# Small products moved to even key tiles in a long cross attention, and heads exchanged over the array's quarters in a short one

## The chip, the cores and the metric

One Trainium2 chip, one core. The metric is the device time of one launch in microseconds (us), the median of several runs. The program is written by hand for five engines that run in parallel and meet at semaphores: TensorE (PE in the profile, with its weight loads as PEld), VectorE (DVE), ScalarE (ACT), GpSimd (POOL), and the sync engine (SP), which issues the transfers.

## The reference, cut to what matters

A decoder of two layers on x of 32 batches x 56 rows x 128. Each layer adds three parts to x: a self attention, a cross attention and an expert layer. The two cross attentions are what the change touches:

```python
# L0: 16 heads of 64, keys 0..55 matter, as the causal mask hides the rest
q = (query @ Wq + bq); k = (ctx @ Wk + bk); v = (ctx @ Wv + bv)
attn = softmax(q k^T / 8 + causal)
out = (attn v) @ Wo + bo
# L1: 16 heads of 8, all 1500 keys, rotary positions, no mask
q, k = rope(x @ Wq.T), rope(ctx @ Wk.T)
out = (softmax(q k^T / sqrt(8)) (ctx @ Wv.T)) @ Wo.T
```

## The kernel before, in words

Six stages follow one another: L0 attention, L0 cross attention, L0 experts, L1 attention, L1 cross attention, L1 experts. Each engine has its own list of instructions, in order; `w.wait_ge` puts a semaphore wait into it. PSUM is `ps`, eight banks of 128 x 512. `free[bank]` holds the mark that says when a bank may be written again.

**Short cross attention (`l0_xattn`, lines 511 to 817).** A loop over 16 tiles t of two batches (b = 0, 1). One iteration's order on TensorE is in `pe` (lines 664 to 684): `scores(t)`, `turn(t-1)`, `queries(t+2)`, `apply(t-1)`, `keys(t+2)`, `project(t-1)`, `values(t+1)`, a transpose of the next norm, and in between some early products of the expert stage (`early`). Heads go in pairs 2c + r, c = 0..7, r = 0, 1. The halves of the partitions carry r for the inputs. `scores` (line 611) multiplies head half r of batch b: rows 64r of the array, output partitions 64b, bank r. Its result goes through maximum, subtraction, exponential, sum, reciprocal and division (VectorE, ScalarE, POOL) in `E`, which `turn` transposes to `PT`: now partitions 64r hold the keys of head r, and columns 64b the queries of batch b. `values` (line 584) puts head half r at partitions 64r of `V`. `apply` (line 641) multiplies the two: rows 64r of the array and output partitions 64r, for b = 0 and 1 next to each other in the columns; four head pairs g fill one of the banks 6 and 7, and each g is announced alone (`applied`, twice per tile), so ScalarE's copy to `CT` (line 774) and `project` (line 656) follow by halves. `values` writes banks 6 and 7 as well.

**Long cross attention (`l1_xattn`, lines 1625 to 2303).** 32 batches b, 12 key tiles kt of 128 keys each; n = 12b + kt is a step. `order()` (line 1789) yields one list of steps, and each engine walks the whole list and does its part of each step (`pe_step`, `dve_step`, `act_step`, `pool_step`, `sp_step`). A step n holds:

- `score`: 8 products of 112 columns into two banks (line 2034). ScalarE exponentiates them in two halves of 448 columns into `Pb` (line 2206).
- `peak`: two products of 500 columns into two of the banks 4 to 7 (line 2010), a part of the maximum for the batch after; VectorE reduces them (line 2127).
- at odd n, two `apply` steps, n-3 and n-2: 8 products each into bank 3 (line 2050).
- what `side(b)[kt]` names. The singles are `keys` (kt 6, 8, 10; two instructions of 500 columns, line 1987) and `values` (kt 0, 2, 4; eight of 128 columns, line 1996), whose results ScalarE copies out. The small products are `full` (kt 9, line 2019: completes the queries of b+1 with their shift; VectorE adds, line 2139), `fold` (kt 5, line 2059: transposes the sums of b-1; VectorE divides, line 2147 to 2151), `turn` (kt 11, line 2065: transposes back; ScalarE copies), and for odd b `out` (kt 1, line 2071: output product; VectorE adds to x) and `finish` (kt 7: transpose of the next norm; ScalarE copies); once `query` (batch 2, kt 3). All of them have odd kt, and `order()` puts them between the two applies. The other steps (`high`, `low`, `blend`, `mask`, `shift`, `halve`, `rest`, transfers) stand after them. `blend` on VectorE (line 2120) stands at kt 7, 9 and 11.

Banks are handed out in lines 1849 to 1861, in the list's order: peaks alternate between banks 4, 5 and 6, 7; `score` takes two and every single or small product one bank of a ring of three, 0, 1, 2 (from the end of batch 30 on of seven). An allocation waits, through `free`, for the one that held that bank before: a score half for its exponential, a single for ScalarE's copy, `full`, `fold` and `out` for VectorE.

## Time and profile before

| what | value |
|---|---|
| median of 3 runs | 1420.91 us (1417.23 to 1422.62) |
| the profiled execution's own time | 1424.63 us |
| its span, first to last instruction | 1422.8 us |
| mean granted TensorE clock | 0.942 |
| PE busy / DVE busy / ACT busy / POOL busy | 1272.9 / 1062.3 / 799.4 / 837.7 us |

The span is the time from the first to the last instruction of the profiled execution; its own time has what lies around it as well. Busy times of engines overlap. In a timeline row "[0.49 <-PE ps L2034]" means that the engine stood idle 0.49 us before it and that line 2034 on PE ended that. One `f32` product is issued as two instructions, each with its weight load.

### The profile page before, as it was taken

What the parts mean: (1) busy time and instruction counts of PE and PEld (TensorE: products, weight loads), DVE (VectorE), ACT (ScalarE), POOL (GpSimd) and SP (SyncE); (2) the same over time, 40 slices, a digit from 0 to 9 for tenths busy, and PEclk for the clock granted to TensorE, in tenths of its full rate; (3) what the DMA queues carried; (4) which work ended last, traced back from release to release, by engine and by line L of the source; (5) the groups of instructions that cost most, each with busy time, mean ns of one, the idle gap of its engine ahead of it and who ended that gap; (6) DMA issues with size and microseconds to landing.
All of it is one profiled execution on the core that took longest, in us unless ns stands there. A gap on an engine that the chain in (4) does not pass through costs nothing.

```text
span 1422.8 us, 41872 instructions
## 1 busy us (share of the span) xinstructions
PE 1272.9 (89%) x17134; PEld 881.7 (62%) x17134; DVE 1062.3 (75%) x1817; ACT 799.4 (56%) x1760; POOL 837.7 (59%) x839
## 2 busy tenths in 40 slices
PE   6787999999697899668999999999999999868977
PEld 4556877768694566434556655666666656546956
DVE  6795676756376888686878898888988997853635
ACT  2441334336363234136768888888887887646521
POOL 6575332252366666468767877787778776642042
PEclk9887999999799799979999999999999999989989
DMA  5000800004321503375776666566656654442111
GB/s 137 1 2 28 279 2 2 7 26 141 113 73 36 84 1 77 83 150 126 140 156 138 116 148 143 133 123 141 146 129 118 147 139 99 106 134 71 45 41 45
DMA packets 84847, 136.15 MB, mean 96 GB/s; under 512 B 19809, under 2 KB 68322, under 8 KB 81314
## 3 DMA queue, kind: packets, MB, share of 16 engines
q1 hardware_dynamic: 80946, 125.87, 38.3%
q0 software_dynamic: 3712, 7.61, 1.8%
q8 instruction: 137, 2.24, 0.8%
q14 instruction: 52, 0.43, 0.1%
HBM read 98.38 MB, written 40.76 MB: 98 GB/s over the span
## 4 chain that ended last, share of the span: by engine, by line
PE 46%; DVE 4%; ACT 4%; issue 2%; another core or an unknown queue 2%; DMA 1%; POOL 1%; DVEq 0%; ACTq 0%; SPq 0%; POOLq 0%
PE ps L2050 11%; PE ps L2034 7%; PE ps L1987 7%; PE ps L1996 5%; PE ps L2010 5%; ACT ARENA L2206 3%; PE ps L2512 2%; PE ps L2476 2%; DVE ARENA L2127 2%; PE ps L2059 1%; PE ps L2523 1%; PE ps L2486 1%; PE ps L2019 1%; DMA ARENA<-key_parts 1%
## 5 line engine op out<-in xcount | busy, mean ns | idle before, releaser
L2127 DVE TENSOR_REDUCE ARENA<-ps 112x2 f32<-112x1000 f32 x384 | 454.9, 1196 | 92.6 <-PE ps L2010 83.1
L2206 ACT ACTIVATE ARENA<-ps 128x448 f32<-128x448 f32 (+1 forms) x768 | 376.5, 547 | 96.6 <-PE ps L2034 87.7
L2255 POOL TENSOR_TENSOR ARENA<-ARENA 64x500 f32<-64x500 f32 x192 | 219.4, 1143 | 34.4 <-ACT ARENA L2184 10.8
L2050 PE MATMUL ps<-ARENA 128*17 128x112 f32 x6144 | 217.0, 267 | 3.5 <-issue 3.5
L2034 PEld LDWEIGHTS ps<-ARENA 64*128 64x128 bf16 (+1 forms) x3072 | 88.8, 97 | 142.7 <-ACT ARENA L2206 88.1
L2050 PEld LDWEIGHTS ps<-ARENA 128*17 128x17 f32 x6144 | 132.7, 98 | 63.9 <-issue 54.3
L2034 PE MATMUL ps<-ARENA 64*128 64x112 bf16 (+1 forms) x3072 | 147.5, 215 | 25.0 <-ACT ARENA L2206 18.5
L2010 PE MATMUL ps<-ARENA 64*112 64x500 bf16 x768 | 152.9, 390 | 12.1 <-DVE ARENA L2127 8.9
L131 POOL TENSOR_TENSOR rs<-rs,mhalf 128x1 f32<-128x1 f32 x96 | 73.1, 763 | 128.0 <-DVE rs L126 127.7
L2261 POOL TENSOR_TENSOR ARENA<-ARENA 128x500 f32<-128x500 f32 x96 | 134.7, 1403 | 8.5 <-DVE ARENA L2120 1.1
L2266 POOL TENSOR_TENSOR ARENA<-ARENA 128x500 bf16<-128x500 f32 x96 | 103.2, 1087 | 40.3 <-ACT ARENA L2190 40.3
L1996 PE MATMUL ps<-ARENA 128*128 128x128 f32 (+1 forms) x768 | 111.4, 289 | 1.7 <-ACT ARENA L2206 1.0
L1996 PEld LDWEIGHTS ps<-ARENA 128*128 128x128 f32 (+1 forms) x768 | 94.1, 191 | 25.6 <-issue 21.0
L1987 PE MATMUL ps<-ARENA 128*128 128x500 f32 x192 | 108.1, 646 | 1.4 <-DVE ARENA L2101 0.9
L2120 DVE TENSOR_TENSOR ARENA<-ARENA 128x500 f32<-128x500 f32 x96 | 84.2, 878 | 0.0
L2184 ACT COPY ARENA<-ps 128x500 f32<-128x500 f32 x96 | 55.3, 577 | 48.7 <-PE ps L1987 39.9
L2197 ACT COPY ARENA<-ps 128x512 f32<-128x512 f32 x96 | 56.5, 588 | 30.8 <-PE ps L1996 30.8
L160 ACT COPY XT<-ps 128x128 f32<-128x128 f32 x96 | 25.6, 271 | 83.4 <-PE ps L155 82.2
L800 POOL TENSOR_TENSOR ARENA<-ARENA 128x896 f32<-128x896 f32 x16 | 27.0, 1688 | 75.5 <-DVE ARENA L729 75.5
L1276 ACT ACTIVATE ARENA<-ps,ARENA 128x128 f32<-128x128 f32 x168 | 47.7, 373 | 36.8 <-PE ps L986 26.2
L2190 ACT CAST ARENA<-ARENA 128x500 bf16<-128x500 f32 x96 | 59.6, 620 | 14.6 <-POOL ARENA L2261 13.4
L2010 PEld LDWEIGHTS ps<-ARENA 64*112 64x112 bf16 x768 | 53.4, 131 | 20.5 <-DVE ARENA L2127 16.1
(331 smaller groups left out, 2367.3 us busy)
## 6 DMA issues: line engine op xcount, KB each, us to landing
ARENA<-key_parts SPq DMA_DIRECT2D x192, 187.5 KB, 5.1
ARENA<-in_ctxT SPq DMA_DIRECT2D x96, 250.0 KB, 3.5
key_parts<-ARENA SPq DMA_DIRECT2D x64, 375.0 KB, 3.7
slots<-in_c_blank SPq DMA_DIRECT2D x2, 1472.0 KB, 12.5
results<-ARENA SPq DMA_DIRECT2D x42, 64.0 KB
last_slots<-in_c_blank SPq DMA_DIRECT2D x1, 2144.0 KB, 12.7
ARENA<-in_L_ffn_W SPq DMA_DIRECT2D x1, 2048.0 KB, 8.6
ARENA<-in_L_ffn_W SPq DMA_DIRECT2D x4, 512.0 KB, 9.8
```

Of the source, the lines that this page charges most:

```text
L131: e.tensor_tensor(rs[:, t:t + 1], rs[:, t:t + 1], mhalf[:, 0:1], ALU.pow).then_inc(ln(INV, k, t)[0], 1)
L1987: e.matmul(ps[:, b1, 0:500], wk, C[b % 3][:, 500 * ch:500 * ch + 500], start=True, stop=True) \
L1996: m = e.matmul(ps[0:ROWS[kt], b1, 128 * k:128 * k + 128], C[b % 3][:, KT * kt:KT * kt + ROWS[kt]], wv, start=True, stop=True)
L2010: m = e.matmul(ps[0:112, b1 + h, 0:500], Q0[r, b % 3, g].rearrange("p j s -> p (j s)"), KS[b % 4][r, g, 500 * ch:500 * ch + 500], start=Tr ...
L2034: m = e.matmul(ps[0:ROWS[kt], b1[h], 112 * g:112 * g + 112], KS[b % 4][r, g, KT * kt:KT * kt + ROWS[kt]], Q1[r, b % 2, 112 * g:112 * g + 112],
L2050: m = e.matmul(ps[32 * c:32 * c + 17, 3, 112 * u:112 * u + 112], V[b % 3][0:ROWS[kt], kt, x, :], Pb[0:ROWS[kt], n % NP_, 112 * x:112 * x + ...
L2120: e.tensor_tensor(T1[:, n % 3, :], T0[:, n % 2, :], cos[:, 500 * ch:500 * ch + 500], ALU.mult) \
L2127: e.tensor_reduce(mxp[0:112, b % 2, 2 * g:2 * g + 2, ch], ps[0:112, b1:b1 + 2, 0:500], AX, ALU.max) \
L2206: e.activation(Pb[0:ROWS[kt], n % NP_, 448 * h:448 * h + 448], ps[0:ROWS[kt], b1[h], 0:448], ACT.Exp, bias=0.0, scale=1.0).then_inc(exped. ...
L2255: e.tensor_tensor(T2[r:r + 64, :], T0[64 - r:128 - r, n % 2, :], sin[64 - r:128 - r, sl], ALU.mult) \
L2261: e.tensor_tensor(T1[:, n % 3, :], T1[:, n % 3, :], T2, ALU.add).then_inc(k_sum.sem, 1)
L2266: e.tensor_tensor(Kl[:, sl], T1[:, (3 * b + ch) % 3, :], Kh[:, sl], ALU.subtract).then_inc(k_lo.sem, 1)
```

## The change: what it does

In the short attention the head of half r goes to half r ^ b: for the second batch of a tile the two heads of a pair change places, in the scores' banks and in `V`. `apply` writes output partitions 64 (r ^ b), one bank per batch b instead of one per four head pairs, signals once per tile, and the copies to `CT` go by batch. `project` waits for both copies.

In the long attention every small product moves to an even kt: `full` 9 to 10, `fold` 5 to 4, `turn` 11 to 6, `out` 1 to 0, `finish` 7 to 8, `query` 3 to 2. On all engines but VectorE it stands behind the peak and ahead of applies and singles; on VectorE, whose list is made with `order("dve")`, it stands behind the score and ahead of the peak. The banks are still handed out by `order()` without an argument.

```diff
--- before.py
+++ after.py
@@ -543,7 +543,7 @@
             scored, maxed, shifted, exped = (signal(n, 16) for n in ("scored", "maxed", "shifted", "exped"))
             summed, inverted, divided = signal("summed", 16), signal("inverted", 16), signal("divided", 16)
             turned, p_cp = signal("turned", 32), signal("p_cp", 32)
-            applied, c_cp = signal("applied", 32), signal("c_cp", 32)
+            applied, c_cp = signal("applied", 16), signal("c_cp", 32)
             projected, joined, added = signal("projected", 16), signal("joined", 16), signal("added", 16)
 
             def load(e, w):
@@ -586,7 +586,7 @@
                 for b in range(2):
                     w.wait_ge(*free[V_BANK + b])
                     for r in range(2):
-                        m = e.matmul(ps[64 * r:64 * r + 56, V_BANK + b, :], ck[:, 2 * t + b, :], wr[:, r],
+                        m = e.matmul(ps[64 * r:64 * r + 56, V_BANK + b, :], ck[:, 2 * t + b, :], wr[:, r ^ b],
                                      start=True, stop=True)
                     m.then_inc(v_mm.sem, 1)
                     free[V_BANK + b] = v_cp(2 * t + b + 1)
@@ -623,7 +623,7 @@
                             n = 56 * (2 * (t % 2) + b)
                             for r in range(2):
                                 rows = slice(64 * r, 64 * r + 64)
-                                m = e.matmul(ps[64 * b:64 * b + 56, r, 56 * c:56 * c + 56], qT[rows, i, c % 4, n:n + 56],
+                                m = e.matmul(ps[64 * b:64 * b + 56, r ^ b, 56 * c:56 * c + 56], qT[rows, i, c % 4, n:n + 56],
                                              kT[rows, i, c % 4, n:n + 56], start=False, stop=True, skip_group_check=True)
                     m.then_inc(scored.sem, 1)
                     free[0] = free[1] = shifted(t + 1)
@@ -640,23 +640,24 @@
 
                 def apply(t):
                     w.wait_ge(*v_cp(2 * t + 2))
-                    for g in range(2):
-                        w.wait_ge(*free[C_BANK + g])
-                        w.wait_ge(*p_cp(2 * t + g + 1))
-                        for c in range(4 * g, 4 * g + 4):
-                            for b in range(2):
-                                for r in range(2):
-                                    n = 128 * (c % 4) + 64 * b
-                                    m = e.matmul(ps[64 * r:64 * r + 64, C_BANK + g, n:n + 64],
-                                                 V[64 * r:64 * r + 56, t % 2, b, 64 * c:64 * c + 64],
-                                                 PT[64 * r:64 * r + 56, c, 64 * b:64 * b + 64], start=True, stop=True)
-                        m.then_inc(applied.sem, 1)
-                        free[C_BANK + g] = c_cp(2 * t + g + 1)
+                    for b in range(2):
+                        w.wait_ge(*free[C_BANK + b])
+                    for c in range(8):
+                        w.wait_ge(*p_cp(2 * t + c // 4 + 1))
+                        for b in range(2):
+                            for r in range(2):
+                                o = 64 * (r ^ b)
+                                m = e.matmul(ps[o:o + 64, C_BANK + b, 64 * c:64 * c + 64],
+                                             V[64 * r:64 * r + 56, t % 2, b, 64 * c:64 * c + 64],
+                                             PT[64 * r:64 * r + 56, c, 64 * b:64 * b + 64], start=True, stop=True)
+                    m.then_inc(applied.sem, 1)
+                    for b in range(2):
+                        free[C_BANK + b] = c_cp(2 * t + b + 1)
 
                 def project(t):
                     w.wait_ge(*free[O_BANK])
                     for c in range(8):
-                        w.wait_ge(*c_cp(2 * t + c // 4 + 1))
+                        w.wait_ge(*c_cp(2 * t + 2))
                         m = e.matmul(ps[:, O_BANK, 0:128], CT[:, c, :], wo[:, c, :], start=(c == 0), stop=(c == 7))
                     m.then_inc(projected.sem, 1)
                     free[O_BANK] = joined(t + 1)
@@ -741,7 +742,7 @@
 
             def act_values(e, w, t):
                 if t >= 2:
-                    w.wait_ge(*applied(2 * t - 2))
+                    w.wait_ge(*applied(t - 1))
                 for b in range(2):
                     w.wait_ge(*v_mm(2 * t + b + 1))
                     e.copy(V[0:120, t % 2, b, :], ps[0:120, V_BANK + b, :]).then_inc(v_cp.sem, 1)
@@ -757,7 +758,7 @@
                     if 1 <= t <= NT:
                         for g in range(2):
                             if t >= 2:
-                                w.wait_ge(*applied(2 * t - 2))
+                                w.wait_ge(*applied(t - 1))
                             w.wait_ge(*turned(2 * t - 1 + g))
                             e.copy(PT[:, 4 * g:4 * g + 4, :], ps[:, T_BANK + g, :].rearrange("p (k n) -> p k n", k=4)) \
                                 .then_inc(p_cp.sem, 1)
@@ -767,11 +768,11 @@
                             .then_inc(exped.sem, 1)
                     early(e, w, t, "exped")
                     if 1 <= t <= NT:
-                        for g in range(2):
+                        for b in range(2):
                             if t >= 2:
                                 w.wait_ge(*projected(t - 1))
-                            w.wait_ge(*applied(2 * t - 1 + g))
-                            e.copy(CT[:, 4 * g:4 * g + 4, :], ps[:, C_BANK + g, :].rearrange("p (c n) -> p c n", c=4)) \
+                            w.wait_ge(*applied(t))
+                            e.copy(CT[:, :, 64 * b:64 * b + 64], ps[:, C_BANK + b, :].rearrange("p (c n) -> p c n", c=8)) \
                                 .then_inc(c_cp.sem, 1)
                     if t + 1 < NT:
                         act_values(e, w, t + 1)
@@ -1701,7 +1702,7 @@
                 if b + 3 < B:
                     f[6].append(("mask", b + 3))
                 if b + 1 < B:
-                    f[9].append(("full", b + 1))
+                    f[10].append(("full", b + 1))
                 if b + 3 < B and b >= 2:
                     f[0].append(("low", b + 3, 0))
                 if b + 3 < B and b:
@@ -1731,13 +1732,13 @@
                     f[6].append(("shift", b + 1))
                     f[7][:0] = [("halve", b + 1), ("rest", b + 1)]
                 if b >= 1:
-                    f[5].append(("fold", b - 1))
-                    f[11].append(("turn", b - 1))
+                    f[4].append(("fold", b - 1))
+                    f[6].append(("turn", b - 1))
                 if b >= 3 and b % 2:
-                    for kt, step in ((1, "out"), (3, "norm"), (6, "scale"), (7, "finish")):
+                    for kt, step in ((0, "out"), (3, "norm"), (6, "scale"), (8, "finish")):
                         f[kt].append((step, (b - 3) // 2))
                 if b == 2:
-                    f[3].append(("query", 3))
+                    f[2].append(("query", 3))
                 if b and b + 2 < B:
                     for i in (4, 5):
                         f[i - 4].append(("stack", b + 2, i))
@@ -1786,7 +1787,7 @@
                     f[10].append(("turn_slots", 1))
                 return f
 
-            def order():
+            def order(engine=None):
                 yield from (("clear", 0), ("mask", 0), ("mask", 1), ("keys", 2, 0), ("keys", 2, 1))
                 for k in range(12):
                     yield ("peak", 0, k)
@@ -1805,21 +1806,24 @@
                     yield ("peak", 1, k)
                 for n in range(B * NK + 2):
                     b, kt = divmod(n, NK)
+                    steps = side(b)[kt] if n < B * NK else []
+                    small = [x for x in steps if x[0] in ("full", "fold", "turn", "out", "finish", "query")]
+                    singles = [x for x in steps if x[0] in ("keys", "values")]
                     if n < B * NK:
                         yield ("score", b, kt)
+                        if engine == "dve":
+                            yield from small
                         if kt < 6 and b + 1 < B:
                             yield ("peak", b + 1, 6 + kt)
                         if kt >= 6 and b + 2 < B:
                             yield ("peak", b + 2, kt - 6)
-                    steps = side(b)[kt] if n < B * NK else []
-                    short = [x for x in steps if kt % 2 and x[0] in ("full", "fold", "turn", "out", "finish", "query")]
+                        if engine != "dve":
+                            yield from small
                     if n >= 3 and n % 2:
                         yield ("apply", *divmod(n - 3, NK))
-                        yield from short
                         yield ("apply", *divmod(n - 2, NK))
-                    singles = [x for x in steps if x[0] in ("keys", "values")]
                     yield from singles
-                    yield from [x for x in steps if x not in short and x not in singles]
+                    yield from [x for x in steps if x not in small and x not in singles]
                     if n >= 3 and kt == 1:
                         yield ("own", b - 1)
                     if n == B * NK:
@@ -2165,7 +2169,7 @@
 
             def dve(e, w):
                 w.wait_ge(*c1_in(len(loads)))
-                for step in order():
+                for step in order("dve"):
                     dve_step(e, w, step)
 
             def early_dve(e, w, t):
```

## Rows read from the trace of the kernel before

**Rows 1.** The page's chain that ended last, share of the span by engine.

```profile
PE 46%; DVE 4%; ACT 4%; issue 2%; another core or an unknown queue 2%; DMA 1%; POOL 1%; DVEq 0%; ACTq 0%; SPq 0%; POOLq 0%
```

**Rows 2.** Windows of the two stages; start:end, us, busy (instructions): PE, PEld, DVE, ACT, POOL; clock; DMA; GB/s.

```profile
137.00:332.00 195.00, 187.78 (x2862) 149.38 (x2861) 129.97 (x221) 79.56 (x140) 69.11 (x67) 0.98 0.23 70
727.00:1183.00 456.00, 451.19 (x7926) 279.94 (x7916) 401.94 (x504) 372.30 (x818) 354.51 (x324) 1.00 0.62 134
```

**Rows 3.** Timeline, short attention: start us, duration us, engine, line, operation, out<-in, count [idle<-releaser].

```profile
150.07 2.08 PE L650 MATMUL ps<-ARENA 56*64 56x64 f32 x64
...
151.27 0.58 ACT L774 COPY ARENA<-ps 128x512 f32<-128x512 f32 x1 [0.40 <-PE ps L650]
...
152.09 1.78 PE L579 MATMUL ps<-ARENA 128*128 128x224 f32 x8
152.20 0.59 ACT L774 COPY ARENA<-ps 128x512 f32<-128x512 f32 x1 [0.35 <-PE ps L650]
...
153.70 1.95 PE L660 MATMUL ps<-ARENA 128*128 128x128 f32 x16
...
157.93 1.05 PE L626 MATMUL ps<-ARENA 64*56 64x56 f32 x64
```

**Rows 4.** Timeline, two late iterations of the short attention.

```profile
283.28 0.39 PE L650 MATMUL ps<-ARENA 56*64 56x64 f32 x6 [0.41 <-issue]
...
321.57 2.02 PE L660 MATMUL ps<-ARENA 128*128 128x128 f32 x16 [0.49 <-ACT ARENA L774]
```

**Rows 5.** Timeline, long attention: an even step, an odd one, the next score.

```profile
898.78 0.37 PE L2034 MATMUL ps<-ARENA 64*128 64x112 bf16 x8
...
899.25 0.98 ACT L2206 ACTIVATE ARENA<-ps 128x448 f32<-128x448 f32 x2 [0.49 <-PE ps L2034]
...
899.29 1.11 PE L1987 MATMUL ps<-ARENA 128*128 128x500 f32 x2
...
900.34 0.24 PEld L2034 LDWEIGHTS ps<-ARENA 64*128 64x128 bf16 x8 [0.75 <-ACT ARENA L2206]
900.37 0.37 PE L2034 MATMUL ps<-ARENA 64*128 64x112 bf16 x8
...
900.88 0.96 PE L2050 MATMUL ps<-ARENA 128*17 128x112 f32 x32
...
901.78 0.37 PE L2034 MATMUL ps<-ARENA 64*128 64x112 bf16 x8
```

**Rows 6.** Groups by line, long attention, 727 to 1183 us: busy us, mean ns | idle before.

```profile
L2127 DVE TENSOR_REDUCE ARENA<-ps 112x2 f32<-112x1000 f32 x270 | 320.5, 1196 | 51.7 <-PE ps L2010 48.1
L2206 ACT ACTIVATE ARENA<-ps 128x448 f32<-128x448 f32 x493 | 242.6, 547 | 45.8 <-PE ps L2034 45.4
```

**Rows 7.** Timeline, odd steps with turn, fold and full, each with its next score.

```profile
886.96 0.40 PE L2034 MATMUL ps<-ARENA 64*92 64x112 bf16 x8
...
888.73 0.37 PE L2034 MATMUL ps<-ARENA 64*128 64x112 bf16 x8
...
896.69 0.37 PE L2034 MATMUL ps<-ARENA 64*128 64x112 bf16 x8
...
897.72 0.62 PE L2059 MATMUL ps<-ident,ARENA 128*56 128x128 f32 x4
...
903.37 0.37 PE L2034 MATMUL ps<-ARENA 64*128 64x112 bf16 x8
...
904.39 0.37 PE L2019 MATMUL ps<-ARENA 112*128 112x112 bf16 x4
...
905.21 0.37 PE L2034 MATMUL ps<-ARENA 64*128 64x112 bf16 x8
```

**Rows 8.** Timeline, first score of batch 16, 17 and 18.

```profile
969.64 0.37 PE L2034 MATMUL ps<-ARENA 64*128 64x112 bf16 x8
...
989.49 0.37 PE L2034 MATMUL ps<-ARENA 64*128 64x112 bf16 x8
...
1009.94 0.37 PE L2034 MATMUL ps<-ARENA 64*128 64x112 bf16 x8
```

## The prediction

> **What bounds the kernel now.** I read the chain of waits first: TensorE holds 46% of the span and no other engine over 4% [rows 1]. Then the windows of the two stages that the diff touches [rows 2]. In the short attention (L0, 137 to 332 us) TensorE is busy 187.78 of 195 us, in the steady part of the long one (L1, 727 to 1183 us) 451.19 of 456; both run at a granted clock of 0.98 to 1.00. Busy here does not mean indispensable, so the timelines decide where a shorter or longer product moves the end. The long stage repeats exactly: a batch of twelve steps takes 19.85 us if its number is even, 20.45 if odd [rows 8], and it has 32 batches. "Step" below is one key tile; its first score matmul is time 0.
>
> **Part one: the exchanged heads.** Now the score products reach all four 64x64 quarters of the array (row half r, column half b), and 64 matmul instructions take 1.05 us. The apply products keep r for rows and for columns, so only two quarters are used, and their 64 instructions take 2.08 us [rows 3]. Per quarter that is 66 ns an instruction in the scores (1.05/16) and 65 in the apply (2.08/32): the instruction's pace in its own quarter is the same, only the number of quarters differs. After the change the apply goes to (0,0), (1,1), (0,1), (1,0). By 65 ns and 16 per quarter it would take 1.04 us; scaled by columns from the scores (64 instead of 56) 1.05 x 64/56 = 1.20. The saving is 0.88 to 1.04 us an iteration; I take 0.93.
>
> What is given up: the first copy to CT no longer starts at half of the apply (151.27, while the apply runs until 152.15); both copies now follow its end. Two copies of 0.58 and 0.59 need about 1.3 us with their handovers, and the keys product that stands between apply and project issues for 1.6 us (152.09 to 153.70) [rows 3]. So the cover holds while there is a keys product. The last iterations have none: there project already waits 0.49 us for the first copy, and it will wait for the second as well, about 0.5 more [rows 4]. From the twelfth iteration on the apply is also broken by stalls of 0.41 us that wait for nothing shown [rows 4]; I cannot say that they shrink. The score, softmax and divide of an iteration end one iteration ahead of their use, and VectorE is busy 130 of 195 us, so nothing else is near. Sum: 11 iterations at 0.93 are 10.2, three with stalls at half are 1.4, the last two cancel: **-12 us**. Bounds: -8 (nine iterations at 0.88) to -16 (sixteen at 1.0). ScalarE's two copies read 64-column runs at the same size; I cost that at nothing, since ScalarE is busy 80 of 195 us.
>
> A rule speaks against this edit. The two row halves of a column half write different banks before and after, but after the change different row halves write one bank in the score products too. In the trace the apply already does exactly that (r = 0 and r = 1 both into bank 6 or 7), and its 65 ns a quarter show no queueing; one at a time 64 instructions would take at least 64 x 65 = 4.2 us, not 2.08 [rows 3]. The Trainium skill (TensorEngine Tiling (Array Packing), Restrictions and Gotchas) says that different row tiles cannot use the same PSUM bank at the same time; by it, taken as a queue, the scores would fall to two quarters. That is a rival below.
>
> **Part two: small products at even steps.** A step without a small product is the base. Even: score, peak, then keys or values. Score at 898.78, projection at 899.29 (+0.51), next score at 900.37: 1.57 us. Odd: score, peak, two applies: 900.37 to 901.78, 1.41 [rows 5]. Odd steps with a small product between the applies: fold 896.69 to 898.78, 2.09; full 903.37 to 905.21, 1.85; turn 886.96 to 888.73, 1.77 [rows 7]. So the move takes away 0.68, 0.43 and 0.35: 1.46 us in each batch. Out and finish, in odd batches only, now cost 0.60 together, the difference of the periods [rows 8].
>
> What it adds is decided by banks, not by the products' length. Scores, projections and small products rotate over banks 0, 1, 2; a score takes two. An even step without a small product uses three: S, S, K. With one it uses four: S, S, small, K. So the keys or values product gets the bank of **this step's own first score half**, and must wait until ScalarE has exponentiated it. In the profile the exponentials start at 899.25, 0.47 after the score [rows 5], and one lasts 0.547 [rows 6]; the first ends at +1.02. TensorE follows ScalarE by 0.11 (the pair ends at 900.23, the weights of the next score load at 900.34). So the projection starts at +1.13 to +1.16 instead of +0.51. The small product itself, at most 0.56 to 0.62 long (the fold [rows 7]), ends by then and is hidden. The projection then needs its 1.05 to 1.08 to the next score (899.29 to 900.37), and the step takes 2.20 to 2.24, not 1.57 to 1.60: **+0.63 for each small product**.
>
> Queued behind that waiting projection on TensorE are the next score and peak, and ScalarE waits for that score, so nothing catches up. ScalarE would have to be earlier for it to be hidden, and its exponential cannot start before the score has ended.
>
> Per even batch: 3 x 0.63 = 1.89 less 1.46 is +0.43. Per odd batch: 2 x 0.63 = 1.26 less 0.60 more, +1.09. VectorE now takes the small product before the peak reduction. It waits for a product that stands behind the peak on TensorE, and the reduction (1.20 us [rows 6]) is queued behind it; the peak that needs those banks comes two steps later, 3.6 us, so this is covered except after full: there VectorE can still have the blend of the odd step in hand, and the next score uses full's bank. No row shows that order; the reduction and the blend could be late by nothing or by 0.2 us a batch, and I take the middle, 0.1. ScalarE's turn and finish copies stand behind the exponentials as now. None of the moved steps issues a DMA or has a part on POOL or SP; the masks on POOL that wait for full need it a batch later.
>
> Mean: (0.53 + 1.19)/2 = 0.86 us a batch. It counts for some 22 of the 32 batches; the batches at both ends also wait for loads and for the routing of the last stage, which I did not work out and count as even: 0.86 x 22 = **+19 us**. Bounds: +9 (odd and even batches at half of their net) to +27 (0.86 in all 32).
>
> **Sum.** -12 + 19 = +7. On the profiled execution's own 1424.63 us that is 1432; its time lies 3.7 above the median of the three runs, 1420.91, on whose scale I state it: **1428.5 us**. Own range of this case: 1419 to 1438 (the bounds of both parts, not all at one end).
>
> **Rivals.**
> *The projection is not held* (not slower). Place: the even steps. If the first exponential were done when the small product ends, the small product would only lengthen the step by what it takes, or by less, as the next score's weights already sit idle 0.75 us for ScalarE [rows 5]. Then the long stage gains between nothing and half of 1.46 a batch, 0 to -17, say -8; with the -12: 1401. It decides when the first exponential ends by +0.6 to +1.0 and not at +1.02. Against it: ScalarE starts at +0.47 because it waits 0.49 for the score. For it: TensorE could already be running late against ScalarE in some steps. Chance 0.20.
> *The four quarters do not overlap* (the change does not do what it says). If column halves shared by two row halves queue, the apply stays at 2.08, with copies later: 1420.91 + 19 = 1440. Against: the scores do it at 66 ns. Chance 0.12.
> *Shared banks queue.* Two of four score quarters then wait for the other two, so the scores take the 2.1 us of two quarters and the apply stays: 1.05 x 16 = +17, with the 19: 1457. Against: the 65 ns in the apply. Chance 0.04. The Trainium skill's rule cited above would give this.
> *The long stage loses less* because the wait is caught up in the odd steps: near 1421. Chance 0.09.
>
> **How the numbers follow.** The forecast has 0.55. No change is what lies within 0.5%, 7.1 us, about what a measurement of this kernel can tell. The forecast's +7 sits on that line: 0.29 of it slower, 0.26 within. Slower: 0.29 + 0.12 + 0.04 = 0.45. Within: 0.26 + 0.09 + 0.02 of the first rival = 0.37. Faster: the rest of that rival, 0.18. The range 1406 to 1441 leaves out most of the first rival (0.13) and the top (0.07).
>
> **What would show it.** Right: apply at 1.04 to 1.20 for 64 instructions and iterations shorter by 0.9; even steps with a small product at 2.2 with the projection's weights waiting for the exponentials (L2206's line), odd steps all at 1.41; batches at about 20.3 and 21.6. Wrong: even steps with a small product under 2.0, odd ones above 1.5, or an apply above 1.5.

## The result and the profile after

| what | value |
|---|---|
| kernel after, median of 6 runs | 1440.98 us (1438.94 to 1444.01) |
| kernel before, median of 6 runs beside them | 1421.02 us (1417.23 to 1422.62) |
| ratio after to before | 1.0144, 95% interval 1.0126 to 1.0163 |
| profiled execution after, its own time / span | 1439.12 us / 1437.3 us |

The change costs 20 us; the forecast was 7.5. The two profiled executions lie only 14.5 us apart: that of before is 3.6 above its median, that of after 1.9 below. By the first scores of the batches, the 14.5 fall as follows: the long attention begins 10.3 us earlier (615.54 instead of 625.84), its batches 0 to 3 take 3.2 more (104.60 for 101.44), batches 4 to 27 21.9 more (513.02 for 491.08), all behind them 0.3 less. Of the 10.3, 7.4 are there at the short attention's last score (308.76 for 316.11), and 2.4 of these are not the change's: from the first score to the second it took 6.55 us at a granted clock of 1.00, before 8.91 at 0.72, and short_only, which has the exchange as well, took 8.90 at 0.72.

The window of the steady part of the long attention after (columns as in [rows 2]):

```profile
712.00:1197.00 485.00, 447.41 (x8062) 286.98 (x8061) 399.24 (x511) 375.05 (x832) 394.23 (x332) 1.00 0.61 130
```

In [rows 2] TensorE was idle 4.8 of 456 us in the long attention. Now it is idle 37.6 of 485, at a granted clock of 1.00 as before: new waits, not a slower clock.

The timeline of the second iteration in the short attention, to be laid beside [rows 3]:

```profile
147.98 1.16 PE L650 MATMUL ps<-ARENA 56*64 56x64 f32 x64
149.07 1.78 PE L579 MATMUL ps<-ARENA 128*128 128x224 f32 x8
149.21 1.07 ACT L775 COPY ARENA<-ps 128x512 f32<-128x512 f32 x2 [1.15 <-PE ps L650]
150.69 1.95 PE L661 MATMUL ps<-ARENA 128*128 128x128 f32 x16
```

The 64 instructions of apply take 1.16 us, not 2.08; both copies follow its end, and the keys product (L579) covers them: project starts at 150.69 right behind it.

The first score of batches 16, 17 and 18, as in [rows 8], then an even step with the fold in it (key tile 4 of batch 13), from the timeline of the long attention after:

```profile
974.23 0.37 PE L2038 MATMUL ps<-ARENA 64*128 64x112 bf16 x8
...
994.56 0.37 PE L2038 MATMUL ps<-ARENA 64*128 64x112 bf16 x8
...
1016.54 0.37 PE L2038 MATMUL ps<-ARENA 64*128 64x112 bf16 x8
```

```profile
917.65 0.37 PE L2038 MATMUL ps<-ARENA 64*128 64x112 bf16 x8
...
918.11 0.98 ACT L2210 ACTIVATE ARENA<-ps 128x448 f32<-128x448 f32 x2 [0.50 <-PE ps L2038]
...
918.16 0.62 PE L2063 MATMUL ps<-ident,ARENA 128*56 128x128 f32 x4
918.71 0.94 PEld L2000 LDWEIGHTS ps<-ARENA 128*128 128x128 f32 x8 [0.20 <-ACT ARENA L2210]
...
919.80 0.37 PE L2038 MATMUL ps<-ARENA 64*128 64x112 bf16 x8
```

The even batch takes 20.33 us, the odd one 21.98 (before 19.85 and 20.45 [rows 8]). The step with the fold takes 2.15 us: its values product (L2000) starts 1.06 behind the score, because it waits for this step's own first exponential (L2210), as the prediction had it. But the steps are not the whole of it. Key tile 2 of the odd batch, from the same timeline:

```profile
913.61 0.37 PE L2038 MATMUL ps<-ARENA 64*128 64x112 bf16 x8
...
914.36 0.61 ACT L2194 CAST ARENA<-ARENA 128x500 bf16<-128x500 f32 x1 [0.59 <-POOL ARENA L2265]
...
915.11 0.98 ACT L2210 ACTIVATE ARENA<-ps 128x448 f32<-128x448 f32 x2
...
916.21 0.24 PEld L2038 LDWEIGHTS ps<-ARENA 64*128 64x128 bf16 x8 [1.12 <-ACT ARENA L2210]
```

There is no small product in this step, and yet it takes 2.60 us, where it took 1.60. ScalarE stands idle for 0.59 us because its next instruction, the cast of the keys' high part (L2194), waits for POOL's sum (L2265); the cast and a copy come first, and the exponentials start 1.50 behind the score instead of some 0.5.

Median length of the twelve steps over batches 4 to 25, us, from the starts of the first score's weight load in the trace (the runs below the kernels come in the experiments; o out, T turn, F fold, f finish, U full: the small products at their places after):

```
key tile                    0    1    2    3    4    5    6    7    8    9   10   11   batch
even batch  before        1.63 1.41 1.90 1.44 1.60 2.09 1.56 1.44 1.56 1.86 1.61 1.75  19.85
            after         1.68 1.44 2.03 1.44 2.15 1.41 2.26 1.41 1.56 1.44 2.10 1.43  20.33
            spare_bank    1.68 1.44 2.31 1.44 1.96 1.41 2.01 1.41 1.56 1.44 1.75 1.43  19.83
            cast_late     1.68 1.44 1.60 1.41 2.24 1.41 2.26 1.41 1.56 1.44 2.10 1.43  19.97
            best3         1.77 1.44 1.60 1.41 1.96 1.41 2.01 1.41 1.56 1.44 1.75 1.43  19.19
odd batch   before        1.63 1.95 1.60 1.41 1.60 2.09 1.56 1.82 1.56 1.86 1.61 1.75  20.45
            after         2.28 1.41 2.60 1.44 2.15 1.41 2.26 1.41 2.10 1.41 2.10 1.43  21.98
            spare_bank    2.08 1.41 3.08 1.44 1.96 1.41 2.01 1.41 1.62 1.41 1.76 1.43  21.01
            cast_late     2.28 1.41 1.60 1.41 2.24 1.41 2.26 1.41 2.10 1.41 2.10 1.43  21.05
            best3         2.08 1.41 1.60 1.41 1.96 1.41 2.01 1.41 1.93 1.41 1.76 1.43  19.81
small product after         o                   F         T         f         U
```

### The profile page after: what moved, and what is told of

It reads as the page before. It is cut to its first block and busy times, and to the rows that moved or that the text cites. A ratio compares the mean times of both kernels' runs of the same rounds, so it can differ in the third digit from the quotient of the medians.

```text
span 1437.3 us, 41853 instructions
## 1 busy us (share of the span) xinstructions
PE 1237.8 (86%) x17134; PEld 865.6 (60%) x17134; DVE 1056.3 (73%) x1817; ACT 793.7 (55%) x1760; POOL 873.4 (61%) x839
## 3 DMA queue, kind: packets, MB, share of 16 engines
q8 instruction: 137, 2.24, 0.7%
## 5 line engine op out<-in xcount | busy, mean ns | idle before, releaser
L2210 ACT ACTIVATE ARENA<-ps 128x448 f32<-128x448 f32 (+1 forms) x768 | 377.0, 547 | 63.1 <-PE ps L2038 51.7
L2259 POOL TENSOR_TENSOR ARENA<-ARENA 64x500 f32<-64x500 f32 x192 | 257.6, 1342 | 33.4 <-ACT ARENA L2188 9.5
L2054 PE MATMUL ps<-ARENA 128*17 128x112 f32 x6144 | 191.6, 264 | 3.4 <-issue 3.1
L2054 PEld LDWEIGHTS ps<-ARENA 128*17 128x17 f32 x6144 | 139.3, 98 | 48.7 <-issue 47.2
L2014 PE MATMUL ps<-ARENA 64*112 64x500 bf16 x768 | 152.6, 390 | 13.7 <-DVE ARENA L2131 12.2
L2265 POOL TENSOR_TENSOR ARENA<-ARENA 128x500 f32<-128x500 f32 x96 | 132.0, 1375 | 8.4 <-DVE ARENA L2124 1.0
L1991 PE MATMUL ps<-ARENA 128*128 128x500 f32 x192 | 107.8, 645 | 24.9 <-ACT ARENA L2210 23.5
L2000 PE MATMUL ps<-ARENA 128*128 128x128 f32 (+1 forms) x768 | 113.5, 292 | 2.7 <-ACT ARENA L2210 2.4
L2000 PEld LDWEIGHTS ps<-ARENA 128*128 128x128 f32 (+1 forms) x768 | 96.2, 194 | 25.6 <-issue 12.1
L2194 ACT CAST ARENA<-ARENA 128x500 bf16<-128x500 f32 x96 | 58.7, 612 | 27.1 <-POOL ARENA L2265 22.3
L160 ACT COPY XT<-ps 128x128 f32<-128x128 f32 x96 | 25.5, 270 | 83.2 <-PE ps L155 81.8
L2124 DVE TENSOR_TENSOR ARENA<-ARENA 128x500 f32<-128x500 f32 x96 | 68.5, 714 | 0.0
L2014 PEld LDWEIGHTS ps<-ARENA 64*112 64x112 bf16 x768 | 52.4, 130 | 23.1 <-DVE ARENA L2131 19.5
```

The source lines that it names most:

```text
L1991: e.matmul(ps[:, b1, 0:500], wk, C[b % 3][:, 500 * ch:500 * ch + 500], start=True, stop=True) \
L2000: m = e.matmul(ps[0:ROWS[kt], b1, 128 * k:128 * k + 128], C[b % 3][:, KT * kt:KT * kt + ROWS[kt]], wv, start=True, stop=True)
L2014: m = e.matmul(ps[0:112, b1 + h, 0:500], Q0[r, b % 3, g].rearrange("p j s -> p (j s)"), KS[b % 4][r, g, 500 * ch:500 * ch + 500], start=Tr ...
L2054: m = e.matmul(ps[32 * c:32 * c + 17, 3, 112 * u:112 * u + 112], V[b % 3][0:ROWS[kt], kt, x, :], Pb[0:ROWS[kt], n % NP_, 112 * x:112 * x + ...
L2124: e.tensor_tensor(T1[:, n % 3, :], T0[:, n % 2, :], cos[:, 500 * ch:500 * ch + 500], ALU.mult) \
L2210: e.activation(Pb[0:ROWS[kt], n % NP_, 448 * h:448 * h + 448], ps[0:ROWS[kt], b1[h], 0:448], ACT.Exp, bias=0.0, scale=1.0).then_inc(exped. ...
```

## The experiments

All ratios are to the kernel before, run on the same chip beside each kernel. The medians of before were 1421.02 us for after, 1415.63 for short_only, long_only, spare_bank and cast_late, 1415.46 for dve_plain, best1 and best2, and 1418.18 for short_again, query_back and best3.

| run | edit | median us (runs) | ratio to before, 95% interval |
|---|---|---|---|
| after | the change | 1440.98 (6) | 1.0144 (1.0126 to 1.0163) |
| short_only | exchange of heads alone | 1411.40 (12) | 0.9980 (0.9956 to 1.0005) |
| short_again | the same once more | 1410.04 (12) | 0.9950 (0.9924 to 0.9975) |
| long_only | long attention's order alone | 1442.02 (4) | 1.0180 (1.0140 to 1.0221) |
| spare_bank | after, small products in a peak bank | 1424.49 (5) | 1.0066 (1.0033 to 1.0099) |
| cast_late | after, cast from tile 1 to 3 | 1419.51 (10) | 1.0024 (0.9994 to 1.0054) |
| dve_plain | after, VectorE's part behind the peak | 1450.55 (5) | 1.0243 (1.0212 to 1.0275) |
| query_back | after, query product back | 1433.54 (4) | 1.0111 (1.0067 to 1.0154) |
| best1 | bank, cast and constants | 1398.98 (6) | 0.9878 (0.9844 to 0.9911) |
| best2 | before's order, heads, cast, constants | 1409.87 (12) | 0.9951 (0.9929 to 0.9974) |
| best3 | bank, cast and query | 1395.11 (6) | 0.9839 (0.9803 to 0.9874) |

### One part at a time

**short_only** and **short_again** are the kernel before with the diff's lines up to the copies to `CT`, **long_only** with the others:

```
  short_only:  + ps[64 * r:64 * r + 56, V_BANK + b, :], ck[:, 2 * t + b, :], wr[:, r ^ b]   and what follows from it
  long_only:   + small = [x for x in steps if x[0] in ("full", "fold", "turn", "out", "finish", "query")]
               + for step in order("dve"):                                                  and side(b)'s places
```

> Before with the short attention's exchange alone; the long attention as before. The theory formed on the traces: only about 7 of the 16 iterations gain the 0.92 us that the apply loses, because iterations 1 to 3 then wait for VectorE steps that wait for constants, and 8 and 11 to 14 for other things: 7 to 10 us faster than before (1411 to 1414). The prediction's own term: 12 us faster (1409). A rival, that the four quarters don't run beside each other: no difference (1421).

> The exchange of the heads alone once more, for a narrower interval: the first time gave a ratio of 0.998 (0.9956 to 1.0005), 3 us, where the trace's first part shows 7 and the prediction's term is 12. By the trace: 0.995. By the first measurement: 0.998. By the prediction's term: 0.9915.

> Before with the long attention's order alone; the heads as before. The theory formed on the traces (even steps with a small product wait for their own exponential, and in odd batches tile 2 besides for ScalarE's cast): about 25 us slower than before (1446). The prediction's own term: 19 us slower (1440). A rival, that the two parts of the change hinder each other: about 10 to 15 slower alone.

Measured: the heads give 3 and 7 us, so the term of 12 does not stand; the order costs 25.5 (0.0180 x 1415.63), so the term of 19 is too small. Together they come to 18 to 23, with the change's 20 between. Where the heads' gain stops is to be read in the starts of the scores, one row an iteration. The timeline of the kernel after, second to sixth score, then the waits in its window 145 to 181 us (line, releaser: us in total, times, longest):

```profile
143.44 1.05 PE L626 MATMUL ps<-ARENA 64*56 64x56 f32 x64
154.91 1.05 PE L626 MATMUL ps<-ARENA 64*56 64x56 f32 x64
167.18 1.05 PE L626 MATMUL ps<-ARENA 64*56 64x56 f32 x64
179.19 1.05 PE L626 MATMUL ps<-ARENA 64*56 64x56 f32 x64
189.79 1.05 PE L626 MATMUL ps<-ARENA 64*56 64x56 f32 x64
```

```profile
DVE ARENA L1233 <- DMA ARENA<-in_c_count: 4.5, 1, 4.5
...
PE ps L661 <- ACT ARENA L775: 2.6, 2, 1.4
```

From the fifth score on (179.19) an iteration takes 10.60 us (189.79 - 179.19), 0.92 less than before's 11.52; this is the whole gain of apply. But the three before it take 11.47, 12.27 and 12.01, against 11.37, 11.52 and 11.52; in short_only, whose first iteration was as long as before's, they take 10.73, 11.05 and 11.77. There VectorE waits up to 4.5 us for constants of later stages, with the softmax queued behind that, and project waits for ScalarE's copies. The full gain comes in only 7 of the 15 iterations between the 16 scores. From the first score to the last short_only takes 171.60 us, before 178.46: 6.9 less.

What holds the later ones is to be read at project. The ninth iteration before, then the ninth and the last after:

```profile
234.75 1.95 PE L660 MATMUL ps<-ARENA 128*128 128x128 f32 x16
```

```profile
229.38 2.02 PE L661 MATMUL ps<-ARENA 128*128 128x128 f32 x16 [0.84 <-ACT ARENA L775]
...
314.73 2.02 PE L661 MATMUL ps<-ARENA 128*128 128x128 f32 x16 [1.90 <-ACT ARENA L775]
```

The ninth takes 12.24 us, before 12.08. Its copies to `CT` stand in ScalarE's list behind the softmax's exponential, which comes late there, behind a sine of 1.91 us and two table loads of 1.28 each; they end at 229.24, and project waits for them although the keys product stands between. The thirteenth and fourteenth (12.87 and 12.61, before 12.94 and 12.87) have the "issue" stalls: the weight loads of their applies take 3.30 and 2.52 us, before 3.36 and 2.78. In the fifteenth (13.97, before 12.94) apply is as long as before too, and project waits 1.31 us for the copies instead of 0.38; in the sixteenth 1.90 instead of 0.49 [rows 4].

### The bank

**spare_bank** gives the small products of the even steps the first bank of the next peak pair:

```
+ elif step[0] in ("full", "fold", "turn", "out", "finish") and step != ("full", 0) and len(banks) == 3:
+     at[step] = 4 + 2 * (pair % 2)
  elif step[0] in ("keys", "values", "full", "fold", "turn", "out", "finish", "route", "count"):
```

> The changed kernel, with the small products of the even steps in the first bank of the next peak pair, so that the keys and values no longer take the bank of their own step's first score half. If that bank and its exponential are the cost: steps of 2.1 to 2.28 us fall to about 1.6, the odd batch from 22.0 to about 20.6 and the even one from 20.3 to 19.5, some 26 us faster than the changed kernel (1415). If the small product's own length or VectorE's new order is the cost: no difference within 3 us (1441).

Measured: 0.8% less than the change's ratio, some 11 us, not 26; by the trace batches 4 to 27 take 496.58 us instead of 513.02. The waits in the window 727 to 1183 us, of the kernel after and of spare_bank (whose lines are 2 higher), followed by spare_bank's own step with the fold:

```profile
PE ps L1991 <- ACT ARENA L2210: 19.9, 54, 0.6
...
PEld ps L2000 <- ACT ARENA L2210: 8.4, 33, 0.4
```

```profile
ACT ARENA L2196 <- POOL ARENA L2267: 16.2, 22, 1.1
...
PEld ps L2071 <- DVE ARENA L2133: 10.7, 22, 0.5
...
PEld ps L1993 <- ACT ARENA L2212: 2.4, 11, 0.2
```

```profile
910.32 0.37 PE L2040 MATMUL ps<-ARENA 64*128 64x112 bf16 x8
...
910.84 0.35 PEld L2065 LDWEIGHTS ps<-ident,ARENA 128*56 128x56 f32 x4 [0.22 <-DVE ARENA L2133]
...
911.19 0.94 PEld L2002 LDWEIGHTS ps<-ARENA 128*128 128x128 f32 x8
...
912.28 0.37 PE L2040 MATMUL ps<-ARENA 64*128 64x112 bf16 x8
```

The keys' and values' waits for the exponential (L1991 and L2000) are all but gone, so the bank is the cause of that wait. But without it the step falls to 1.96, not to 1.6: now the weights of score, peak, fold and values follow each other on TensorE (910.84 + 0.35 = 911.19). The fold's own length lay hidden under the wait and comes out when the wait goes. Of the step's excess of 0.55 (2.15 against 1.60) the edit takes 0.19, at the turn 0.25, at full 0.35. At the turn the borrowed bank has a price of its own: the turn's weights (L2071) wait up to 0.5 us for VectorE's reduction of the peak that held it, and those of `out` likewise, so how much of what is left there is the product's own length was not separated. And the time won is partly handed on: tile 2 grows to 2.31 and 3.08, as the cast's wait for POOL rises from 6.4 us in 11 waits (its row is in the next part) to 16.2 in 22.

### The cast at key tile 2

**cast_late**:

```
- for ch, kt in ((0, 0), (1, 3), (2, 5)) if b == 1 else ((1, 1), (2, 5)):
+ for ch, kt in ((0, 0), (1, 3), (2, 5)) if b == 1 else ((1, 3), (2, 5)):
```

The edit takes POOL's subtraction behind the cast (`low`) along, from tile 2 to tile 4.

> The changed kernel, with the second half of the mask's high part (its POOL steps and ScalarE's cast) taken from key tile 1 to tile 3 in batches from 2 on. If tile 2's 2.60 us in odd batches comes from the cast that waits for POOL's sum in front of the exponentials: tile 2 falls to about 1.65 to 2.1 in odd batches and from 2.03 to about 1.65 in even ones, 10 to 14 us faster than the changed kernel (1428 to 1431). If tile 2 is long for another reason, or tile 4 takes the wait over: no difference within 3 us (1441).

Measured: 1.2% less than the change's ratio, 17 us; by the trace batches 4 to 27 take 499.27 us instead of 513.02. First the wait in the kernel after, window 727 to 1183 us, then tile 2 of an odd batch in cast_late's timeline:

```profile
ACT ARENA L2194 <- POOL ARENA L2265: 6.4, 11, 0.6
```

```profile
902.53 0.37 PE L2038 MATMUL ps<-ARENA 64*128 64x112 bf16 x8
...
903.03 0.98 ACT L2210 ACTIVATE ARENA<-ps 128x448 f32<-128x448 f32 x2
...
904.15 0.37 PE L2038 MATMUL ps<-ARENA 64*128 64x112 bf16 x8
```

The exponentials follow at +0.50 and the step takes 1.60 in both kinds of batch. Tile 4 grows by 0.09 (2.15 to 2.24), so little of the wait is taken over there. So the change's largest single cost in odd batches was not a bank: it was ScalarE's fixed order, in which a cast that waits for POOL stands ahead of exponentials that wait for nothing but the score.

Why POOL is late shows in the lines of the window 727 to 1183 us (busy us, mean ns), before, after and in dve_plain (next part: after, with VectorE's part of the small products behind the peak again), and in a stretch of the timeline after:

```profile
L2255 POOL TENSOR_TENSOR ARENA<-ARENA 64x500 f32<-64x500 f32 x133 | 148.2, 1115 | 16.7 <-issue 2.7 <-POOL ARENA L2279 2.4
...
L2120 DVE TENSOR_TENSOR ARENA<-ARENA 128x500 f32<-128x500 f32 x67 | 58.5, 874 | 0.0
```

```profile
L2259 POOL TENSOR_TENSOR ARENA<-ARENA 64x500 f32<-64x500 f32 x128 | 172.8, 1350 | 16.1 <-issue 2.7 <-POOL ARENA L2283 2.4
...
L2124 DVE TENSOR_TENSOR ARENA<-ARENA 128x500 f32<-128x500 f32 x64 | 42.9, 671 | 0.0
```

```profile
L2259 POOL TENSOR_TENSOR ARENA<-ARENA 64x500 f32<-64x500 f32 x126 | 155.5, 1234 | 15.9 <-issue 2.7 <-POOL ARENA L2283 2.2
...
L2124 DVE TENSOR_TENSOR ARENA<-ARENA 128x500 f32<-128x500 f32 x63 | 42.2, 670 | 0.0
```

```profile
905.86 2.46 POOL L2259 TENSOR_TENSOR ARENA<-ARENA 64x500 f32<-64x500 f32 x1
906.72 0.67 DVE L2124 TENSOR_TENSOR ARENA<-ARENA 128x500 f32<-128x500 f32 x1
```

POOL's sine product became 235 ns longer in the mean, VectorE's blend 203 ns shorter. Where both run, one pays: this sine ends 0.93 us behind the end of the blend (908.32 against 907.39), as if it had run only then, and in all 32 such pairs of the window it is 0.92 to 0.93. dve_plain tells what moved the payment. With VectorE's part behind the peak the blend is as short as after (670 ns), so its wait went with the new key tiles and not with VectorE's place ahead of the peak. The sine lies in the middle (1234), and ScalarE's cast has no wait for POOL left: tile 2 of the odd batches takes 1.76 us there, not 2.60. So VectorE's place ahead of the peak is what makes POOL late for the cast, with the reservation that other steps of dve_plain are longer (2.78 us at the fold of odd batches), which gives POOL time too.

### VectorE's place, the query product

**dve_plain**:

```
- for step in order("dve"):
+ for step in order():
```

> The changed kernel with VectorE taking the small product's step behind the peak again, as the other engines do. If VectorE's place matters: its step then ends some 0.7 us later, the next tile's second score half takes the bank that it holds and waits 0.2 to 0.5 us at full, fold and out, and the kernel is about 10 to 20 us slower than the changed one (a ratio to before of 1.021 to 1.028). If VectorE has slack there: no difference (1.014); if it even gets POOL's steps out of VectorE's way: some us faster.

Measured: 1.0% above the change, 14 us. Its timeline at the fold, VectorE's last step of it and the next score:

```profile
917.53 0.35 DVE L2154 TENSOR_TENSOR ARENA<-ps,ARENA 56x64 f32<-56x64 f32 x2
...
918.03 0.37 PE L2038 MATMUL ps<-ARENA 64*128 64x112 bf16 x8 [0.59 <-DVE ARENA L2154]
```

The next score needs the fold's bank and waits for VectorE. So VectorE's part in front of the peaks pays, given the other half of the change, although it costs tile 2.

**query_back** puts the single query product of batch 2 at tile 3, between the applies, with VectorE's steps of it behind the peak:

```
- f[2].append(("query", 3))
+ f[3].append(("query", 3))
- small = [x for x in steps if x[0] in ("full", "fold", "turn", "out", "finish", "query")]
+ short = [x for x in steps if x[0] == "query"]
+ small = [x for x in steps if x[0] in ("full", "fold", "turn", "out", "finish")]
  yield ("apply", *divmod(n - 3, NK))
+ yield from short
```

> The changed kernel with one part undone: the query product of batch 2 back at key tile 3, between the applies, and VectorE's six steps of it behind the peak. If these steps in front of the peaks hold VectorE, so that tile 4 of batch 2 waits for the reductions (6.96 us against 1.63 before): batch 2 falls from 29.3 to about 24 us, the kernel is 3 to 6 us faster than the changed one (a ratio to before of 1.010 to 1.012). If the first batches are long for another reason (transfers of keys): tiles 2 to 5 of batch 2 keep 13 us or more, and the ratio stays 1.014.

Measured: a ratio 0.33% lower, 4.7 us, though the intervals overlap; by the trace batch 2 takes 24.96 us instead of 29.29 (before 23.32). The timeline after, batch 2:

```profile
672.82 0.69 DVE L2102 TENSOR_TENSOR XT<-ps,ARENA 128x512 f32<-128x512 f32 x1 [3.41 <-PE ps L1984]
...
678.00 2.29 DVE L2131 TENSOR_REDUCE ARENA<-ps 112x2 f32<-112x1000 f32 x2
...
679.24 0.66 PE L2014 MATMUL ps<-ARENA 64*112 64x500 bf16 x2 [3.30 <-DVE ARENA L2131]
```

VectorE waits 3.41 us for the query product, spends until 678.00 on it, and only then takes the reductions of two peaks; the third peak (L2014) waits 3.30 us for them. In that wait the granted clock falls: it is 0.50, TensorE's lower level of 1.2 GHz, from 678.3 to 685.1 us. long_only, which has the product in the same place and a clock of 1.00 all through batch 2, takes 26.78 us for it. So about 3.5 us of the batch's 6 are the product's place, and about 2.5 go with the clock.

### Together

**best1** has bank, cast and, in the short attention, VectorE's steps on constants one iteration later; **best2** has the order of before with the heads, the cast and those steps; **best3** has bank, cast and query. The edit of the constants' steps:

```
- if t == 1:
+ if t == 2:
      e.tensor_copy(trib, tri).then_inc(tri_cast.sem, 1)
- if 2 <= t < 10:
-     angles(e, w, t - 2)
+ if 3 <= t < 8:
+     angles(e, w, t - 3)
+ if 8 <= t < 10:
+     angles(e, w, t - 2)
```

> The changed kernel with three edits together: the spare bank, the late cast, and in the short attention VectorE's early steps on loaded constants one iteration later. If bank and cast are two separate costs, their gains add: the even batch comes to about 19.1 us and the odd one to 19.5 (before 19.85 and 20.45), some 18 us faster than the short exchange alone, and iterations 1 to 3 at 10.6 us give about 3 more: a ratio to before of about 0.982 (1390 here). If POOL or ScalarE, with the steps shorter, falls behind again: even 19.6, odd 20.5, a ratio of about 0.993.

> Before's order in the long attention, with the heads exchanged, the late cast and VectorE's early steps on constants one iteration later. Theory: tile 2 of the even batch falls from 1.90 to 1.60 (3 us over the long attention), the short attention gives 7 and the constants 3: a ratio to before of about 0.992 (1404 here). If the order of the change was worth nothing once its two costs are gone, this is as fast as the kernel with all three edits; if the small products at even tiles do gain, it is about 12 us slower than that one.

> The changed kernel with spare bank, late cast and the query product back at tile 3; VectorE's steps on constants as in the changed kernel. Theory: the three costs are separate, batches 4 to 27 as with all edits of the first combined kernel (even 19.19, odd 19.81), batches 0 to 3 some 4 us shorter, the short attention as in the changed kernel: a ratio to before of about 0.985. If moving VectorE's early steps was worth its 3 us, or the query product costs nothing: 0.988 to 0.990.

Measured: best3 is 1.6% faster than before, some 23 us, best1 1.2% and best2 0.5%, both short of what was expected. Bank and cast together take 36.9 us off batches 4 to 27 (513.02 to 476.15 in best1), more than their separate 16.4 and 13.8, since neither hands its gain on to tile 2. So the order of the change is worth having once its two costs are gone: best3's batches take 19.19 and 19.81, best2's 19.60 and 20.53.

Moving the constants' steps was a miss. From best2's timeline the third and fourth score, the thirteenth with the keys product behind it and the next score, then TensorE's busy time and clock in a window (columns as in [rows 2]):

```profile
157.40 1.05 PE L626 MATMUL ps<-ARENA 64*56 64x56 f32 x64
168.00 1.05 PE L626 MATMUL ps<-ARENA 64*56 64x56 f32 x64
...
268.72 1.05 PE L626 MATMUL ps<-ARENA 64*56 64x56 f32 x64
...
275.57 3.24 PE L579 MATMUL ps<-ARENA 128*128 128x224 f32 x8
...
283.24 0.83 PE L626 MATMUL ps<-ARENA 64*56 64x56 f32 x45
```

```profile
275.50:278.50 3.00, 3.00 (x11) 2.65 (x9) 0.00 (x0) 1.07 (x2) 1.05 (x1) 0.54 0.01 4
```

The iterations from the third and fourth score on now take 10.60, so the waits for constants were what held them. But the one from 268.72 takes 14.52, where short_only's takes 12.86, and the stage gets no shorter (171.70 us from first to last score, 171.60 in short_only). It grew by the clock: at a granted 0.54 the keys product takes 3.24 us, where short_only's takes 1.78 at 1.00, and best1 shows the same fall in the same place. Ahead of it TensorE was in the apply with its stalls of 0.4 us; short_only has these too and keeps its clock, so why it fell is open.

## Why the prediction was right and wrong

The direction and the mechanism in the even steps were right; both terms of the sum were mis-sized, in the same direction. Measured one at a time they are -3 to -7 and +25.5; the sum had -12 and +19, and its own range ended at 1438, below the 1440.98 measured.

*The apply at 1.04 to 1.20 us.* Right: 1.16, and the scores kept their 1.05, so shared banks are no queue here and both rivals about the quarters fall. The Trainium skill's sentence in TensorEngine Tiling (Array Packing), Restrictions and Gotchas, that different row tiles cannot access the same PSUM bank at the same time, is not borne out as a delay by these rows, in which the two row halves write different partition halves of one bank.

*"11 iterations at 0.93 are 10.2, three with stalls at half are 1.4."* This step failed. The gain per iteration was right, its count was not: 7 iterations gained 0.92. The three from the second score on are held by VectorE's waits for constants. "So the cover holds while there is a keys product" failed in the ninth, where project waits 0.84 us for copies that ScalarE brings late. The thirteenth and fourteenth gained 0.07 and 0.26, as the stalls kept apply nearly as long as it was. In the last two project waits 0.93 and 1.41 us longer, not "about 0.5 more". An iteration's length had been read in the steady stretch and multiplied.

*"+0.63 for each small product."* Near: +0.49 to +0.70 in the steps, 0.59 in the mean of an odd batch's five. The keys and values wait for their own exponential, and spare_bank shows that the bank is why. What the prediction's price did not say is that the fold still costs 0.36 of its 0.55 once the bank is free. Of the readings behind it three slip by 0.01 to 0.02 (900.37 less 898.78 is 1.59, not 1.57), and nothing hangs on that.

*"Out and finish ... cost 0.60 together, the difference of the periods."* Failed as a reading, in the change's favour: their odd steps gave back 0.54 and 0.41, together 0.95. The difference of the periods also held tile 2, 1.90 in even and 1.60 in odd batches, with the other sign.

*"Per odd batch ... +1.09"* and 0.1 for VectorE. Failed: +1.53. Tile 2 went from 1.60 to 2.60, since ScalarE's cast waits for POOL. The prediction had costed POOL at nothing ("none of the moved steps issues a DMA or has a part on POOL or SP"), but POOL's products run beside VectorE's, and VectorE's order was part of the change. Even batches took +0.48, predicted +0.53, in part by luck: the 0.1 for VectorE behind full does not show (tile 11 takes 1.43), while tile 2 took 0.13 more.

*"The batches at both ends ... which I did not work out and count as even."* Failed, by about 3 us in the two profiled executions: the query product of batch 2, which the diff moves and the prediction passed over, holds VectorE in front of the peaks. Batch 2 alone took 6.0 more and batch 0 2.6 less; the latter differs by 2.2 between short_only and short_again, which are one kernel.

By these rows the long attention's sum is 22 batches at (0.48 + 1.53)/2 = 22.1, and 3.2 for the first four: 25.3, against 25.5 measured. For the short one short_only's trace gives 6.9 from first to last score, the two measurements 3 and 7.

What stays open: what the "issue" stalls inside apply wait for (0.41, 0.40 and 0.39 us in the apply at 272.83, 0.41 before [rows 4]), and why the clock fell in the thirteenth iteration of best1 and best2.

## What to carry to other kernels

When a step is moved on one engine, follow the fixed queues of the others beside it: a conversion that waits for a slow engine costs nothing while it comes late enough, and a whole step once it stands ahead of work that is due. A rotation of banks has a period; a step that takes one bank more than the rotation has must wait for its own first result. A bank from elsewhere removes that wait, but not the step's own work, and it has a wait of its own. Count the iterations that can take a gain before multiplying it, and cost the one-time steps that a diff moves as well.

## What the runs showed of the hardware

VectorE's blend and POOL's sine product, both with two operands in SBUF, lengthen each other: a blend that does not wait takes 0.67 us and a sine 1.06 to 1.07; together a sine took 2.46 in the row above, and the means moved from 874 and 1115 ns to 671 and 1350. The Trainium skill (SBUF — State Buffer, Who interferes with whom) says that a VectorE instruction with two SBUF inputs contends with a GpSimd instruction that reads SBUF, over a shared port pair that is an exclusive lock, and that the order of issue decides who is blocked. The trace agrees that they do not run side by side: the sines end 0.92 to 0.93 us behind the blend. In the row above the sine shows the earlier start, by 0.86 us, and is yet the one that waits; POOL's spans in this profile are rough, so who was first is not settled here.
